# Where the experts' w1 and w3 are split: in each block instead of in the attention

## The diff under test

The experts' w1 and w3 are loaded into one table, w_all, and stay there as they are. The attention splits the shared expert's weights alone. In each block ScalarE rounds the expert's columns out of w_all, and VectorE, after a wait for that, subtracts the result from the same columns. The loads of the experts' weights no longer wait for a free input buffer. The semaphores of the loads are joined into all_ld, for which three engines wait at the end of the attention or the routing.

```diff
@@ decoder @@
-        w_hi = sb("w_hi", [P, E + 1, 2, F], F32R)
-        w_lo = sb("w_lo", [P, E + 1, 2, F], F32R)
+        w_all = sb("w_all", [P, E, 2, F])
+        w_hi = sb("w_hi", [P, 2, F], F32R)
+        w_lo = sb("w_lo", [P, 2, F], F32R)
@@ attention @@
-    w_in = pair("w_in", [P, 2, F])
+    w_in = sb("w_in", [P, 2, F])
@@ attention, sync @@
         def load(n):
 
-            to = w_in[n % 2]
-            if n >= 2:
-                sp.wait_ge(lo_ok, n - 1)
-            e = expert_of(n)
-            if e < E:
-                parts = (m["w1_e"][e], m["w3_e"][e])
+            if n == 0:
+                for k, part in enumerate((m["w1_s"], m["w3_s"])):
+                    sp.dma_start(w_in[:, k, :].rearrange("d (n f) -> d n f", n=NS),
+                                 part.rearrange("n d f -> d n f")).then_inc(w_ld, 16)
+                rows = m["w2_s"].rearrange("n f d -> (n f) d")
             else:
...
-            for k, part in enumerate(parts):
-                at = to[:, k, :] if e < E else to[:, k, :].rearrange("d (n f) -> d n f", n=NS)
-                sp.dma_start(at, part).then_inc(w_ld[n % 2], 16)
...
+                for k, part in enumerate((m["w1_e"][n - 1], m["w3_e"][n - 1])):
+                    sp.dma_start(w_all[:, n - 1, k, :], part).then_inc(all_ld, 16)
+                rows = m["w2_e"][n - 1]
...
@@ attention, scalar @@
         def split_hi(n):
-            act.wait_ge(w_ld[n % 2], 32 * (n // 2 + 1))
-            nc.scalar.activation(w_hi[:, expert_of(n), :, :], w_in[n % 2][:, :, :], ACT.Copy).then_inc(hi_ok, 1)
+            if n == 0:
+                act.wait_ge(w_ld, 32)
+                nc.scalar.activation(w_hi[:, :, :], w_in[:, :, :], ACT.Copy).then_inc(hi_ok, 1)
@@ attention, vector @@
         def split_lo(n):
-            dve.wait_ge(hi_ok, n + 1)
-            nc.vector.tensor_tensor(w_lo[:, expert_of(n), :, :], w_in[n % 2][:, :, :], w_hi[:, expert_of(n), :, :].bitcast(F32),
-                                    ALU.subtract).then_inc(lo_ok, 1)
+            if n == 0:
+                dve.wait_ge(hi_ok, 1)
+                nc.vector.tensor_tensor(w_lo[:, :, :], w_in[:, :, :], w_hi[:, :, :].bitcast(F32),
+                                        ALU.subtract).then_inc(lo_ok, 1)
@@ routing and combine, tensor: up @@
-            nc.tensor.matmul(to, w_hi[:, SHARED, k, w], x_hi[par][:, :], start=True, stop=False)
+            nc.tensor.matmul(to, w_hi[:, k, w], x_hi[par][:, :], start=True, stop=False)
...
@@ experts, scalar: w_high @@
-            nc.scalar.activation(w_hi[r % 2][:, :], columns(w_hi_all, at), ACT.Copy).then_inc(w_hi_ok, 1)
+            nc.scalar.activation(w_hi[r % 2][:, :], columns(w_all, at), ACT.Copy).then_inc(w_hi_ok, 1)
@@ experts, vector: w_low @@
-            nc.vector.tensor_copy(w_lo[r % 2][:, :], columns(w_lo_all, at)).then_inc(w_lo_ok, 1)
+            dve.wait_ge(w_hi_ok, b + 1)
+            nc.vector.tensor_tensor(w_lo[r % 2][:, :], columns(w_all, at), w_hi[r % 2][:, :].bitcast(F32),
+                                    ALU.subtract).then_inc(w_lo_ok, 1)
```

More of the change, by code:

```diff
@@ L129 @@
     top_ok: object
-    w2_ld: object
+    all_ld: object
 def over(ap, n):
@@ L273, in attention @@
     x2_rows, x2T_cols = m["x2_rows"], m["x2T_cols"]
-    w_hi, w_lo, w2, ident = m["w_hi"], m["w_lo"], m["w2"], m["ident"]
+    w_all, w_hi, w_lo, w2, ident = m["w_all"], m["w_hi"], m["w_lo"], m["w2"], m["ident"]
     top_v, top_i, minus_half = m["top_v"], m["top_i"], m["minus_half"]
@@ L323, in attention @@
     ix = sb("ix", [P, GT, 8], U32)
-    small_in, bias_in, bkv_in, consts, bhi_ok, blo_ok, bhl_ok, hi_ok, lo_ok, w2_ld, w2s_ld = sems(
-        "small_in bias_in bkv_in consts bhi_ok blo_ok bhl_ok hi_ok lo_ok w2_ld w2s_ld")
-    x_ld, r_ld, c_ld, w_ld, stored = (sems(f"{n}0 {n}1") for n in ("x_ld", "r_ld", "c_ld", "w_ld", "stored"))
+    small_in, bias_in, bkv_in, consts, bhi_ok, blo_ok, bhl_ok, hi_ok, lo_ok, w_ld, all_ld, w2s_ld = sems(
+        "small_in bias_in bkv_in consts bhi_ok blo_ok bhl_ok hi_ok lo_ok w_ld all_ld w2s_ld")
+    x_ld, r_ld, c_ld, stored = (sems(f"{n}0 {n}1") for n in ("x_ld", "r_ld", "c_ld", "stored"))
     q_ps, k_ps, v_ps, qmax_ok, kvmax_ok, kvbias_ok = sems("q_ps k_ps v_ps qmax_ok kvmax_ok kvbias_ok")
@@ L373, in steps @@
             last(i, at_of(i // 2, i % 2, i))
-    def expert_of(n):
-        return (n - 1) % (E + 1)
     def logit_bank(g):
@@ L415, in load @@
         def load(n):
-            to = w_in[n % 2]
-            if n >= 2:
-                sp.wait_ge(lo_ok, n - 1)
-            e = expert_of(n)
-            if e < E:
-                parts = (m["w1_e"][e], m["w3_e"][e])
-            else:
-                parts = (m["w1_s"].rearrange("n d f -> d n f"), m["w3_s"].rearrange("n d f -> d n f"))
-            for k, part in enumerate(parts):
-                at = to[:, k, :] if e < E else to[:, k, :].rearrange("d (n f) -> d n f", n=NS)
-                sp.dma_start(at, part).then_inc(w_ld[n % 2], 16)
-            rows = m["w2_e"][e] if e < E else m["w2_s"].rearrange("n f d -> (n f) d")
-            sp.dma_start(w2[:, e, :].rearrange("p (c d) -> p c d", c=FC),
-                          rows.rearrange("(c p) d -> p c d", p=P)).then_inc(w2_ld if e < E else w2s_ld, 16)
+            if n == 0:
[3 more added lines that the diff above has]
+                rows = m["w2_s"].rearrange("n f d -> (n f) d")
+            else:
+                for k, part in enumerate((m["w1_e"][n - 1], m["w3_e"][n - 1])):
+                    sp.dma_start(w_all[:, n - 1, k, :], part).then_inc(all_ld, 16)
+                rows = m["w2_e"][n - 1]
+            sp.dma_start(w2[:, (n - 1) % (E + 1), :].rearrange("p (c d) -> p c d", c=FC),
+                         rows.rearrange("(c p) d -> p c d", p=P)).then_inc(all_ld if n else w2s_ld, 16)
         def prepare(n):
@@ L813, in scalar @@
         steps(act, step, FIRST, STAGES, last, split_hi)
-        act.wait_ge(hi_ok, E + 1)
+        act.wait_ge(all_ld, 16 * 3 * E)
     def vector(dve, early):
@@ L986, in vector @@
         steps(dve, step, FIRST, STAGES, last, split_lo)
-        dve.wait_ge(lo_ok, E + 1)
+        dve.wait_ge(all_ld, 16 * 3 * E)
         dve.wait_ge(consts, ALL_CONSTS)
@@ L991, in attention @@
     return Programs(sync=sync, gpsimd=gpsimd, tensor=tensor, scalar=scalar, vector=vector,
-                    done=Attended(stored=stored, l_ps=l_ps, top_ok=top_ok, w2_ld=w2_ld))
+                    done=Attended(stored=stored, l_ps=l_ps, top_ok=top_ok, all_ld=all_ld))
 N_CONSTS, ALL_CONSTS = 14, 24
@@ L1142, in up @@
             w = slice(c * P, (c + 1) * P)
-            nc.tensor.matmul(to, w_hi[:, SHARED, k, w], x_hi[par][:, :], start=True, stop=False)
-            nc.tensor.matmul(to, w_hi[:, SHARED, k, w], x_lo[par][:, :], start=False, stop=False)
-            return nc.tensor.matmul(to, w_lo[:, SHARED, k, w], x_hi[par][:, :], start=False, stop=True)
+            nc.tensor.matmul(to, w_hi[:, k, w], x_hi[par][:, :], start=True, stop=False)
+            nc.tensor.matmul(to, w_hi[:, k, w], x_lo[par][:, :], start=False, stop=False)
+            return nc.tensor.matmul(to, w_lo[:, k, w], x_hi[par][:, :], start=False, stop=True)
         def down(g, c):
@@ L1191, in rest @@
                 down(EARLY - 1, c)
-            pe.wait_ge(attended.w2_ld, 16 * E)
+            pe.wait_ge(attended.all_ld, 16 * 3 * E)
         return chunk, rest
@@ L1384, in experts @@
 def experts(nc, sem, bank, m):
-    w_hi_all, w_lo_all, w2, ident = m["w_hi"], m["w_lo"], m["w2"], m["ident"]
+    w_all, w2, ident = m["w_all"], m["w2"], m["ident"]
     src_tab, dst_tab, w_at = m["src_tab"], m["dst_tab"], m["w_at"]
@@ L1706, in up @@
             w = slice(c * P, (c + 1) * P)
-            nc.tensor.matmul(to, w_hi[:, SHARED, k, w], x_hi[i % 2][:, :], start=True, stop=False)
-            nc.tensor.matmul(to, w_hi[:, SHARED, k, w], x_lo[i % 2][:, :], start=False, stop=False)
-            return nc.tensor.matmul(to, w_lo[:, SHARED, k, w], x_hi[i % 2][:, :], start=False, stop=True)
+            nc.tensor.matmul(to, w_hi[:, k, w], x_hi[i % 2][:, :], start=True, stop=False)
+            nc.tensor.matmul(to, w_hi[:, k, w], x_lo[i % 2][:, :], start=False, stop=False)
+            return nc.tensor.matmul(to, w_lo[:, k, w], x_hi[i % 2][:, :], start=False, stop=True)
         def down(i, c):
```

## What the kernel has to compute

```python
# x is (128, 64, 128) float32; E, F, K = 8, 512, 2; NS = 8 shared parts of 64 columns
x = layernorm(x + attention(x, Wq, bq, Wk, bk, Wv, bv))
x = layernorm(x + cross_attention(x, ctx, ctx))
probs = softmax(flat @ gate_W.T);  top_v, top_i = top_k(probs, 2)
out_e = (silu(flat @ w1_e) * (flat @ w3_e)) @ w2_e        # for each expert e
routed = sum of top_v * out_e over the token's two experts
shared = sum over n of (silu(h @ w1_s[n]) * (h @ w3_s[n])) @ w2_s[n], divided by 8
x = layernorm(x + 0.5 * shared + 0.5 * routed)
```

## The kernel as it stood

| what | value |
|---|---|
| time, median of 3 | 825.56 us |
| the profiled execution, its own time | 827.22 us |
| its span | 825.4 us |
| TensorE busy | 689.0 us (83%) |
| VectorE busy | 480.4 us (58%) |
| ScalarE busy | 480.8 us (58%) |
| GpSimd busy | 461.9 us (56%) |
| ScalarE's copies of w_hi in the blocks | 71, from 316.1 to 732.9 us |
| ScalarE busy from 70 to 80 us (a step with a split) | 9.80 of 10 us |
| the chain that ended last, by engine | PE 69%, DVE 10%, issue 9%, ACT 4% |

### Its profile

How to read it: one execution, slowest core, us unless ns; L and a number is a source line. 1 busy time by engine, 2 the same in 40 slices (tenths; PEclk the granted TensorE clock), 3 DMA queues, 4 the chain that set the end, 5 groups by cost and what they waited for, 6 DMA issues and landing times.

```text
span 825.4 us, 16323 instructions
## 1 busy us (share of the span) xinstructions
PE 689.0 (83%) x5111; PEld 634.8 (77%) x5112; DVE 480.4 (58%) x1434; ACT 480.8 (58%) x1442; POOL 461.9 (56%) x471
## 2 busy tenths in 40 slices
PE   4789999887799998889888899898898988999700
PEld 3667888776689877779888888888898987998600
DVE  2798999966999743343434433343344343444995
ACT  4889999934489822344434545344445453554795
POOL 3378988872111177666666666666666666442232
PEclk9999999979799999999999999999999999999955
DMA  6467555632111152111111111111111112114593
GB/s 175 142 188 221 167 175 180 203 114 96 35 52 30 51 160 71 46 42 43 39 42 46 40 43 39 46 39 45 42 42 41 43 43 41 35 52 125 158 259 84
DMA packets 87267, 72.99 MB, mean 88 GB/s; under 512 B 10066, under 2 KB 72410, under 8 KB 87194
## 3 DMA queue, kind: packets, MB, share of 16 engines
q1 hardware_dynamic: 77808, 53.43, 21.8%
q0 software_dynamic: 9088, 18.63, 8.1%
q10 hardware_dynamic: 298, 0.01, 0.0%
HBM read 50.14 MB, written 21.89 MB: 87 GB/s over the span
## 4 chain that ended last, share of the span: by engine, by line
PE 69%; DVE 10%; issue 9%; ACT 4%; another core or an unknown queue 2%; POOL 2%; DMA 1%; SPq 0%; POOLq 0%; DVEq 0%; ACTq 0%
PE bank L1512 15%; PE bank L1476 9%; PE bank L1477 8%; PE bank L1478 8%; PE bank L1154 4%; PE bank L553 4%; PE bank L1143 3%; PE bank L1145 2%; PE bank L1144 2%; PE bank L548 2%; PE bank L1468 2%; DVE xg L1805 2%; ACT ev L716 2%; PE bank L566 1%
## 5 line engine op out<-in xcount | busy, mean ns | idle before, releaser
L1595 DVE TENSOR_TENSOR s_hT<-s_sg,bank 128x512 f32<-128x512 f32 x142 | 97.6, 687 | 244.5 <-PE bank L1478 90.1
L1476 PE MATMUL bank<-e_x_hi,e_w_hi 128*128 128x256 f32 x568 | 174.6, 307 | 43.4 <-issue 42.6
L1433 POOL DMA_INDIRECT y_rows<-e_y,dst_tab x142 | 145.9, 1028 | 101.1 <-ACT e_y L1544 66.2
L1425 POOL DMA_INDIRECT xg<-x_rows,src_tab x142 | 144.0, 1014 | 73.8 <-issue 41.5
L1478 PE MATMUL bank<-e_x_hi,e_w_lo 128*128 128x256 f32 x568 | 163.2, 287 | 3.2 <-issue 3.2
L1538 ACT ACTIVATE s_sg<-bank 128x512 f32<-128x512 f32 x142 | 85.2, 600 | 137.5 <-PE bank L1478 77.1
L1477 PE MATMUL bank<-e_x_lo,e_w_hi 128*128 128x256 f32 x568 | 163.4, 288 | 1.9 <-issue 1.5
L1476 PEld LDWEIGHTS bank<-e_x_hi,e_w_hi 128*128 128x128 f32 x568 | 110.6, 195 | 50.3 <-issue 49.1
L1512 PE MATMUL bank<-w,s_hT 128*128 x1136 | 138.9, 275 | 0.6 <-issue 0.6
L1512 PEld LDWEIGHTS bank<-w,s_hT 128*128 128x128 f32 x1136 | 133.3, 192 | 0.5 <-issue 0.4
L1477 PEld LDWEIGHTS bank<-e_x_lo,e_w_hi 128*128 128x128 f32 x568 | 111.1, 196 | 3.7 <-issue 3.4
(11 more groups left out here) (168 smaller groups left out, 1479.3 us busy)
## 6 DMA issues: line engine op xcount, KB each, us to landing
yk<-y_rows SPq DMA_DIRECT2D x16, 512.0 KB, 4.5
xT_in<-in_xT_dram SPq DMA_DIRECT2D x16, 256.0 KB, 3.4
x_res<-in_x_dram SPq DMA_DIRECT2D x16, 256.0 KB, 3.7
w_in<-in_L_ffn_w_e_dram SPq DMA_DIRECT2D x16, 256.0 KB, 3.0
c_in<-in_ctx_dram SPq DMA_DIRECT2D x16, 256.0 KB, 2.9
cT_in<-in_ctxT_dram SPq DMA_DIRECT2D x16, 256.0 KB, 3.1
x_rows<-x SPq DMA_DIRECT2D x16, 256.0 KB, 2.4
x2T_cols<-x2T SPq DMA_DIRECT2D x16, 256.0 KB, 2.7
```

Of the source, the lines that this page charges most:

```text
L1425: nc.gpsimd.indirect_dma_start(xg[b % XR][:, t, :], None, x2_rows, bass.IndirectOffsetOnAxis(src_tab[:, i:i + 1], 0)).then_inc(gathered[b ...
L1433: nc.gpsimd.indirect_dma_start(y_rows, bass.IndirectOffsetOnAxis(dst_tab[:, n:n + 1], 0), y[b % R][:, t, :], None).then_inc(scattered[b % ...
L1476: nc.tensor.matmul(at, w_hi[r % 2][:, w], x_hi[r][:, :], start=True, stop=False)
L1595: nc.vector.tensor_tensor(hT[par][:, half * HC:(half + 1) * HC, :].rearrange("p c n -> p (c n)"), sg[half][:, :], bank[2 + half][:, :], AL ...
```

## On the chip

Change in run time: -1.1%.

The changed kernel took 817.55 us (median of 10 runs, 808.95 to 821.47), beside 826.04 us (821.94 to 826.63) for the kernel before: a ratio of 0.989, with an interval of 0.9855 to 0.9925. The forecast was 842 us.

What follows compares the result with a forecast made beforehand. In the blocks TensorE does most of the work, but stalled boundaries wait for VectorE's w_lo cast. 24 us more for the subtraction less 7 us from the attention made 17 us more: 842 us, range 826 to 858.

Steps and rivals of the forecast that it cites:

- the subtraction in the blocks: In the expert blocks, subtraction replacing the w_lo cast adds 0.53 to 0.77 us at about 40 of 71 boundaries: 24 us.
- ScalarE's copy keeps its size: In the expert blocks, ScalarE's copy of the expert's columns stays as large and ends before VectorE gets to the subtraction.
- That reading of the trace: At block boundaries, TensorE's next block waits for VectorE's w_lo cast, with 1.06 us idle at the sampled one.
- The attention's term: In the attention, eight of nine splits go; six early ones give about 1.1 us each, late ones at most one: 7 us back.
- The other side: Cast end only coincides with TensorE's start, VectorE absorbs the subtraction, attention's 7 us kept: 818.5 us; faster had chance 0.13.

## Looking back

### Why the prediction was wrong

The forecast was 842 us against 826.04 us before, by two terms: the subtraction in the blocks, 24 us more, and the splits that leave the attention, 7 us less. The kernel took 817.55 us. The main cause of the gain is the attention: with the splits gone from it and a cast in the blocks as before, the kernel took 813.56 us beside 824.84 us on one chip (11.3 us less), and 802.60 us beside 812.57 us on another (10.0 us less). The subtraction gives some of it back: the whole change took 817.37 us on the first of these chips, 3.8 us more than the attention's part.

**What held.** The subtraction was put at 0.53 to 0.77 us over the cast, and it is 1226 ns against 693 ns. ScalarE's copy keeps its size; it doesn't always end before VectorE gets to the subtraction, which waited for it 15 times, 4.6 us in all. In the kernel before, TensorE does start a delayed block just after w_lo: 29 of its block starts come within 0.2 us after the end of a w_lo, with 40.1 us of idle ahead of them in all. That reading of the trace was no coincidence.

**The step that failed.** "That adds 0.53 to 0.77 us on the path of each such boundary: 40 times 0.6 is 24 us." This takes the stalls as given and lengthens each. But w_lo was only the last link of a stall whose length something else set, and the stalls weren't the same ones after the change: in the changed kernel 13 block starts with idle ahead of them follow a w_lo and not 29, with 21.2 us and not 40.1. One run leaves one gather in two out of the later blocks, so that GpSimd issues at most three indirect DMAs in a block, where most had four. The kernel before then fell from 812.57 to 764.80 us, and TensorE's idle ahead of the blocks' first line was 2.0 us in all, where the profile of the kernel before, on another chip, has 43.4 us. With the subtraction in place of the cast those blocks took 355.4 us and not 354.7, 0.7 us more in all, where the forecast had 24. So the stalls come with GpSimd's indirect DMAs, and the cast is what stands last in them. Without them the longer operation is hidden: with each subtraction done twice no distance from one w_lo to the next is under 5.18 us, so with one subtraction of 1.14 us it is about 4.05 us (4.06 us is the shortest that the changed kernel shows), 0.8 us under TensorE's 4.88 us.

How GpSimd's DMAs lengthen the blocks stays open. It isn't that GpSimd has more to do: 3.69 indirect DMAs a block at 1.29 us are 4.76 us, and a block of the kernel before takes 5.89 us. Nor does an engine wait for them there: every gather has ended 21.9 us or more before its rows are used. What the trace shows is that VectorE starts its products of the hidden values late behind TensorE's recorded matmuls, 46 of 142 by over 0.5 us, 77 us in sum, and the cast stands behind them in its order. With all gathers and with fewer, on one chip, the sums are 52 and 16 us.

**What the subtraction costs, and how.** It isn't free: 3.8 us with the attention's part in place, on one chip (barely clear of the noise), and 12.4 us alone on another, where the kernel before with the subtraction took 824.92 us beside 812.57. Part of it goes over GpSimd. An indirect DMA that starts just after the subtraction takes 1.99 us and not 0.99, and all of them together took 316.0 us in place of 289.9 us. While that lasts, TensorE runs at 4.88 us with no stall, and GpSimd falls behind by up to 16.0 us. Then ScalarE waits 3.6 us for a buffer of e_y, the block's output on its way out, and blocks of 18.1 and 10.3 us follow. The Trainium skill, SBUF — State Buffer, section "Who interferes with whom", says that a VectorE instruction with two inputs in SBUF contends with a GpSimd instruction that reads SBUF, not with one that only writes it, and that the order of issue decides who is blocked. The trace agrees in one order: all 36 indirect DMAs of about 2 us started 0.05 to 0.14 us after a subtraction, and one started 0.16 us before another (446.10 and 446.26 us) took its 0.99 us. In that order the subtraction wasn't held either: none of the 71 took over 1.25 us. The same section has it as inferred that descriptor generation needs the write interface, so that such an instruction wouldn't hold it. An indirect DMA was held here, by 1.0 us; it also reads its row offsets from a table in SBUF, and no run tells which of the two was held.

Why the cost is 4 us in one case and 12 in the other wasn't settled. The kernels with the subtraction are alike: from the first to the last w_lo it takes 413.8 us on the chip of the 12.4 us and 413.5 us on the other. Those with the cast are not: 400.9 us and 414.2 us. (The profiled execution of the whole change was the fastest of its runs, 5 us under its median, so the 3.8 us don't show in these stretches.) On the chip of the 12.4 us TensorE's idle ahead of the blocks' first line was 9.1 us with the cast and 30.8 us with the subtraction, so there it did add stalls. The two parts add up to no gain on that chip, where the whole change wasn't run.

**The attention's term** was too small, 7 us for 10.0 to 11.3. It counted ScalarE's 1.1 us for each of six early splits, nothing for VectorE's 1.5 us and at most 1 us for the late ones. In the kernel before, TensorE got through 161 matmuls from 30 to 60 us, and 202 in the changed one, and the matmuls of the shared expert start at 172.1 us and not at 183.2. A split needed both engines one after the other, in a stretch where ScalarE was busy for 27.3 of 30 us and VectorE for 25.7. That this is why it counts for more than 1.1 us is argued and not shown, as the loads of the weights changed with it.

**The other side** that the forecast named had the attention's 7 us kept and the subtraction absorbed, for 818.5 us. That number came within 1 us, in a direction (faster) that had a chance of 0.13. It came by luck, by two errors against each other: the attention gave 4 us more than that, and the subtraction took about 4 us.

### What to carry to other kernels

An operation that ends just before a stalled engine starts again shows who let it go, not what sets the length of the stall. Before its extra time is multiplied by the number of stalls, follow the stall back to the first thing that was late. Adding up what every engine has to do in one round of the stage isn't enough: here GpSimd's 4.76 us lay under TensorE's 4.88, no engine waited for its DMAs, and the kernel was still 47.8 us faster with about one in four of them left out. A run that takes work away from one engine shows whether the stalls hang on it. And an engine that has room in its own sum can lose it to another's longer operation: with DMAs held for 1.0 us in block after block GpSimd came to be 16 us behind.

### What the runs showed of the hardware that was not expected

- An indirect DMA on GpSimd takes 0.96 to 1.00 us and is followed by 0.30 us before the next. With the subtraction of two tiles in SBUF it became 2.0 us 36 times in the changed kernel; with the cast none was longer than about 1.5 us. Whenever it started during a subtraction (0.05 to 1.0 us after its start), it ended 2.0 to 2.1 us after the subtraction's start; the subtraction kept its 1.23 us.
- In the changed kernel, from 450 to 465 us, while GpSimd issued 12 indirect DMAs without a wait, TensorE issued only 24 matmuls, some of them 1.4 us apart, in a group that has no wait between them, and its granted clock was 0.59 of full speed from 455 to 460 us and 0.50, which is 1.2 GHz, from 460 to 465 us. In the even stretch from 410 to 440 us it issued 260 matmuls. What holds TensorE back there no run here tells.
- The kernel before took 812.57 us on one chip and 824.84 us on another; the ratios of the attention's part agree (0.9894 and 0.9859) though the times don't. With the attention's part alone, the blocks took 400.9 us on the first and 414.2 us on the second.
